# A two-stage residual chain on one core: the recurrence of stage 1 is moved behind its product and LayerNorm 1 ends in another engine

### What is the reference?

```python
ctx = causal_ema(x, tau_ctx)                      # h = alpha*h + x_t along the sequence
wg = sigmoid(concat([x, ctx]) @ Wg.T + bg)        # Wg is 512 x 1024
gated = x * wg
h1 = gelu(x @ Wn1.T + bn1)                        # 128 wide
mod = 0.5 + sigmoid(h1 @ Wn2.T + bn2)             # 2 columns
traces = [causal_ema(gated * mod[..., d], tau[d]) for d in (0, 1)]
temporal = sum_d traces[d] * softmax(blend)[d]
gate = sigmoid(temporal @ Wtemp.T + btemp)
soma = gelu(x @ Wsoma.T + bsoma)
out = (soma * gate) @ Wout.T
x = x + ((out - mean) / sqrt(var + 1e-5) * gamma + beta)
```

### Which lines change?

- The recurrence is linear, so `scan(x) @ Wc` is computed as `scan(x @ Wc)`: the context half of the gate product (`u`) is formed from x_h and x_l, VectorE scans it from the PSUM bank into `ctx_t`, and adds the x half (`v`) to it. The split of ctx into high and low parts is gone. The tanh now works in place in `ctx_t`.
- The blend weights are multiplied in with the modulation, so that the ScalarE `weigh` pass is gone and the blend is a plain addition. ScalarE adds the constant 2 to the modulation rows before they are spread.
- LayerNorm 1: VectorE keeps the statistics, GpSimd works out scale and bias for four tiles at once, and one ScalarE instruction for each tile writes the normalised tile from PSUM. gamma, beta and the residual are applied in stage 2, in a VectorE pass (`y_sum`) on the transposed tiles. Stage 1 stores the transposed x and the normalised tiles in two scratch tensors in place of one, and no longer reads x a second time.
- The low part of x moves from GpSimd to VectorE, the carries of the scans from VectorE to GpSimd.
- TensorE's order in a step is temporal (chunks 0, 1), two transposes, temporal (2, 3), h1, u, v, output, soma, two transposes; u, v and soma rotate over three banks (pt1, pc0, pc1).
- The first block, the last block and the first weights of stage 2 are ordered anew to fit.

```diff
-    x1_tiles = nc.dram_tensor("x1_scratch", (NBLK * TILES, P, E), F32, kind="Internal").ap()
+    n_scratch = nc.dram_tensor("n_scratch", (NBLK, P, TILES, E), F32, kind="Internal").ap()
+    xt_scratch = nc.dram_tensor("xt_scratch", (NBLK, P, NC, BLK), F32, kind="Internal").ap()
...
+        u_bank = [pt[1], pc[0], pc[1], pt[1]]
+        v_bank = [pc[0], pc[1], pt[1], pc[0]]
+        s_bank = [pc[1], pt[1], pc[0], pc[1]]
...
-            def store_x1(j, k):
-                sp.wait_ge(x1_ready, j * TILES + k + 1)
-                sp.dma_start(tile_of(x1_tiles, j, k), x_again[:, k % 2, :]).then_inc(x1_out[k % 2], 16)
+            def store_xt(i):
+                sp.wait_ge(xcopy, i * TILES + TILES)
+                sp.dma_start(block_of(xt_scratch, i), x_t[:, :, :]).then_inc(xt_out, 16)
+            def store_n(j):
+                sp.wait_ge(ln_out, j * TILES + TILES)
+                sp.dma_start(block_of(n_scratch, j), stage_a[:, :, :]).then_inc(n_out, 16)
...
+            def norm1_scale(j):
+                norm_scale(j * 8 + 5, j, ln_mv, ln_rstd)
...
+            def carry_context(i, k):
+                pool.wait_ge(ctx_scan, i * NC + NC)
+                nc.gpsimd.tensor_tensor(carry[:, 0, :], ctx_t[:, :, BLK - 1],
+                                        keep[:, k:k + 1].to_broadcast([P, NC]),
+                                        ALU.mult).then_inc(ctx_carry, 1)
+            def carry_traces(i, m, k):
+                pool.wait_ge(traces, i * (D * NC) + (m + 1) * D)
+                nc.gpsimd.tensor_tensor(carry[:, 1:1 + D, m], stage_b[:, m % 2::2, BLK - 1],
+                                        keep[:, k:k + 1].to_broadcast([P, D]),
+                                        ALU.mult).then_inc(tr_carry, 1)
...
+            def u_chunk(i, m):
+                if m == 1:
+                    after(pe, soma_g, i * NC - 1)
+                if m == 2:
+                    after(pe, soma_g, i * NC)
+                if m == 3:
+                    pe.wait_ge(ctx_scan, i * NC + 1)
+                product(u_bank[m][:, :], of_x(wg_h, wg_l, NC, out_cols(m))).then_inc(u_mm, 1)
...
+            def v_chunk(i, m):
+                if m < 3:
+                    pe.wait_ge(ctx_scan, i * NC + (m + 2))
+                else:
+                    pe.wait_ge(z_sum, i * NC + 1)
+                product(v_bank[m][:, :], of_x(wg_h, wg_l, 0, out_cols(m))).then_inc(v_mm, 1)
+            def soma_chunk(i, m):
+                if m < 3:
+                    pe.wait_ge(z_sum, i * NC + (m + 2))
+                else:
+                    pe.wait_ge(soma_g, i * NC + 1)
+                product(s_bank[m][:, :], of_x(ws_h, ws_l, 0, out_cols(m))).then_inc(soma_mm, 1)
...
-            def step(i):
-                temp_product(i - 1)
-                h1_product(i)
-                soma_product(i, lambda m: mod_product(i) if m == 2 else None)
-                z_product(i)
+            def step_end(i):
+                for m in range(NC):
+                    v_chunk(i, m)
                 for k in range(TILES):
                     out_product(i - 1, k)
-                    turn_x(i + 1, k)
+                for m in range(NC):
+                    soma_chunk(i, m)
+            def step(i):
+                temp_product(i - 1, (0, 1))
+                turn_x(i, 2)
+                turn_x(i, 3)
+                temp_product(i - 1, (2, 3))
+                h1_product(i)
+                u_chunk(i, 0)
+                u_chunk(i, 1)
+                mod_product(i)
+                u_chunk(i, 2)
+                u_chunk(i, 3)
+                step_end(i)
+            def next_x(i):
+                turn_x(i + 1, 0)
+                turn_x(i + 1, 1)
             pe.wait_ge(setup_done, 1)
             for k in range(TILES):
                 turn_x(0, k)
...
             def mod_tanh(i):
                 act.wait_ge(mod_mm, i + 1)
                 nc.scalar.activation(h1[0:D, :], pt[0][0:D, :], ACT.Tanh, bias=col_bn2[0:D, 0:1],
-                                     scale=0.5).then_inc(mod_t, 1)
+                                     scale=0.5).then_inc(mod_raw, 1)
+                act.wait_ge(mod_raw, i + 1)
+                nc.scalar.activation(h1[0:D, :], h1[0:D, :], ACT.Identity, bias=col_two[0:D, 0:1]).then_inc(mod_t, 1)
             def z_tanh(i, m):
-                act.wait_ge(z_mm, i * NC + (m + 1))
-                after(act, temp_lo, i * NC + (m - 1))
-                nc.scalar.activation(tr1[:, m % 2, :], pc[m % 2][:, :], ACT.Tanh, bias=cols["bg"][:, m:m + 1],
+                act.wait_ge(z_sum, i * NC + (m + 1))
+                nc.scalar.activation(ctx_t[:, m, :], ctx_t[:, m, :], ACT.Tanh, bias=cols["bg"][:, m:m + 1],
                                      scale=0.5).then_inc(z_t, 1)
-            def weigh(i, m):
-                act.wait_ge(traces, (i * NC + (m + 1)) * D)
-                act.wait_ge(tr_carry, (i * NC + (m + 1)) * D)
-                nc.scalar.activation(tr0[:, m % 2, :], tr0[:, m % 2, :], ACT.Identity,
-                                     scale=w_blend[:, 0, m:m + 1]).then_inc(weighed, 1)
...
+            def normalise1(j, k):
+                if k == 0:
+                    act.wait_ge(ln_rstd, j + 1)
+                    after(act, n_out, j * 16)
+                nc.scalar.activation(stage_a[:, k, :], pm[k][:, :], ACT.Identity, bias=nbias[:, k:k + 1],
+                                     scale=rstd[:, k:k + 1]).then_inc(ln_out, 1)
...
             def scan_context(i, c):
-                after(dve, ctx_hi, i * NC + (c - 1))
-                after(dve, ctx_lo, i * NC + (c - 1))
-                after(dve, ctx_carry, i * NC + (c - 3))
-                nc.vector.tensor_tensor_scan(ctx_t[:, c % 2, :], alpha[:, 0:1].to_broadcast([P, BLK]), x_t[:, c, :],
+                dve.wait_ge(u_mm, i * NC + (c + 1))
+                if c == 0:
+                    after(dve, ctx_carry, i)
+                nc.vector.tensor_tensor_scan(ctx_t[:, c, :], alpha[:, 0:1].to_broadcast([P, BLK]), u_bank[c][:, :],
                                              carry[:, 0, c:c + 1], ALU.mult, ALU.add).then_inc(ctx_scan, 1)
-            def carry_context(i, c):
-                dve.wait_ge(ctx_scan, i * NC + (c + 1))
-                nc.vector.tensor_scalar(carry[:, 0, c:c + 1], ctx_t[:, c % 2, BLK - 1:BLK],
-                                        keep[:, bass.ds(i + 1, 1)], None, ALU.mult).then_inc(ctx_carry, 1)
-            def split_context(i, c):
-                dve.wait_ge(ctx_hi, i * NC + (c + 1))
-                nc.vector.tensor_tensor(c_l[:, c, :], ctx_t[:, c % 2, :], f32(c_h[:, c, :]),
-                                        ALU.subtract).then_inc(ctx_lo, 1)
...
+            def gate_sum(i, m):
+                if m == 0:
+                    dve.wait_ge(ctx_carry, i + 1)
+                dve.wait_ge(ctx_scan, i * NC + (m + 1))
+                dve.wait_ge(v_mm, i * NC + (m + 1))
+                nc.vector.tensor_tensor(ctx_t[:, m, :], v_bank[m][:, :], ctx_t[:, m, :], ALU.add).then_inc(z_sum, 1)
             def gate_x(i, m):
                 dve.wait_ge(z_t, i * NC + (m + 1))
-                nc.vector.scalar_tensor_tensor(tr1[:, m % 2, :], tr1[:, m % 2, :], 1.0, x_t[:, m, :],
+                nc.vector.scalar_tensor_tensor(ctx_t[:, m, :], ctx_t[:, m, :], 1.0, x_t[:, m, :],
                                                ALU.add, ALU.mult).then_inc(gated, 1)
             def modulate(i, m):
                 dve.wait_ge(gated, i * NC + (m + 1))
                 dve.wait_ge(mod_in, i * 16 + 16)
-                nc.vector.scalar_tensor_tensor(tr0[:, m % 2, :], mod[:, 0, :], 2.0, tr1[:, m % 2, :],
-                                               ALU.add, ALU.mult).then_inc(prods, 1)
-                nc.vector.scalar_tensor_tensor(tr1[:, m % 2, :], mod[:, 1, :], 2.0, tr1[:, m % 2, :],
-                                               ALU.add, ALU.mult).then_inc(prods, 1)
+                after(dve, tr_carry, i * NC + (m - 1))
+                after(dve, temp_lo, i * NC + (m - 1))
+                for d, tr in enumerate((tr0, tr1)):
+                    nc.vector.scalar_tensor_tensor(tr[:, m % 2, :], mod[:, d, :], w_blend[:, d, m:m + 1],
+                                                   ctx_t[:, m, :], ALU.mult, ALU.mult).then_inc(prods, 1)
             def scan_traces(i, m):
-                after(dve, tr_carry, (i * NC + (m - 3)) * D)
                 for d, tr in enumerate((tr0, tr1)):
                     dve.wait_ge(prods, i * (D * NC) + (m * D + d + 1))
                     nc.vector.tensor_tensor_scan(tr[:, m % 2, :], alpha[:, 1 + d:2 + d].to_broadcast([P, BLK]),
-                                                 tr[:, m % 2, :], carry[:, 1 + d, m:m + 1], ALU.mult,
+                                                 tr[:, m % 2, :], carry[:, D - d, m:m + 1], ALU.mult,
                                                  ALU.add).then_inc(traces, 1)
-                for d, tr in enumerate((tr0, tr1)):
```

(228 more changed lines are left out.)

835 lines of the change are left out of this document (340 added, 495 removed).

### What did one profiled run look like?

One profiled execution on the slowest core, in us unless ns is written; L12 is line 12 of the kernel. 1 busy time (PEld: TensorE's weight loads), 2 busy tenths in 40 slices (PEclk: granted clock), 3 DMA queues, 4 the chain that ended last, 5 costly groups with the idle time before them and its releaser, 6 DMA issues. The chain is left out here.

```text
span 830.4 us, 11627 instructions
## 1 busy us (share of the span) xinstructions
PE 779.3 (94%) x3628; PEld 629.9 (76%) x3628; DVE 581.2 (70%) x883; ACT 332.8 (40%) x553; POOL 204.4 (25%) x401
## 2 busy tenths in 40 slices
PE   6989998999899999999999989997999999999997
PEld 5877886787687777777778768775788888888886
DVE  3696695796877878679679579866565656645655
ACT  5535332432423423434334333344635526335331
POOL 2003107107205404313511611835310111100100
PEclk9999999999999999999999999999999999999999
DMA  7211201302302201201221231343321121112102
GB/s 242 76 49 53 76 26 52 102 5 72 101 0 76 76 25 63 85 29 38 64 75 25 51 126 51 102 157 122 115 90 55 57 68 62 64 64 75 38 26 77
DMA packets 38494, 58.39 MB, mean 70 GB/s; under 512 B 10544, under 2 KB 11568, under 8 KB 38464
## 3 DMA queue, kind: packets, MB, share of 16 engines
q1 hardware_dynamic: 38080, 57.48, 21.4%
q0 software_dynamic: 384, 0.53, 0.2%
HBM read 41.19 MB, written 16.81 MB: 70 GB/s over the span
## 5 line engine op out<-in xcount | busy, mean ns | idle before, releaser
L609 PE MATMUL pc<-x_h,wg_h 128*128 128x512 f32 x256 | 102.6, 401 | 0.0
L611 PE MATMUL pc<-x_h,wg_l 128*128 128x512 f32 x256 | 100.7, 393 | 0.0
L610 PE MATMUL pc<-x_l,wg_h 128*128 128x512 f32 x256 | 100.6, 393 | 0.0
L509 POOL TENSOR_TENSOR stage_a<-stage_a,beta_row 128x512 f32<-128x512 f32 x32 | 51.3, 1621 | 116.4 <-DMA stage_a<-in_x_dram 116.3
L1345 DVE TENSOR_TENSOR_SCAN stage_b<-alpha,carry,stage_b 128x512 f32<-128x512 f32 x64 | 79.5, 1284 | 0.0
L1307 DVE SCALAR_TENSOR_TENSOR gate<-gate,soma 128x512 f32<-128x512 f32 x32 | 30.8, 976 | 56.2 <-ACT gate L1001 56.2
L703 PE MATMUL pm<-t_h,wt_h 128*128 128x512 f32 x128 | 52.4, 409 | 14.1 <-DVE stage_a L1400 11.6
L1034 ACT ACTIVATE stage_b<-pc,col_bg 128x512 f32<-128x512 f32 x32 | 22.1, 689 | 107.9 <-PE pc L611 106.8
L1001 ACT ACTIVATE gate<-pm,col_btemp 128x512 f32<-128x512 f32 x32 | 21.6, 689 | 96.3 <-PE pm L705 70.7
L609 PE MATMUL pc<-c_h,wg_h 128*128 128x512 f32 x128 | 50.6, 396 | 6.6 <-DVE c_l L1277 6.6
L611 PEld LDWEIGHTS pc<-x_h,wg_l 128*128 128x128 f32 x256 | 48.4, 189 | 11.0
(11 more groups left out here) (212 smaller groups left out, 1944.2 us busy)
## 6 DMA issues: line engine op xcount, KB each, us to landing
stage_a<-in_x_dram SPq DMA_DIRECT2D x32, 256.0 KB, 3.1
x_scratch<-stage_a SPq DMA_DIRECT2D x32, 256.0 KB, 2.0
x_tok<-x_scratch SPq DMA_DIRECT2D x32, 256.0 KB, 2.7
x_tok<-in_x_dram SPq DMA_DIRECT2D x30, 256.0 KB, 2.7
out_dram<-ctx_t SPq DMA_DIRECT2D x28, 256.0 KB, 2.0
mod<-mod_scratch SPq DMA_DIRECT2D x8, 512.0 KB, 3.6
stage_b<-in_L_cond_weight_dram SPq DMA_DIRECT2D x2, 1024.0 KB, 5.5
stage_a<-in_L_cond_Wsoma_dram SPq DMA_DIRECT2D x1, 1024.0 KB, 9.3
```

Source lines behind the costliest of these rows:

```text
L509: nc.gpsimd.tensor_tensor(x_again[:, k % 2, :], x_again[:, k % 2, :], beta_row[:, :], ALU.add).then_inc(beta_in, 1)
L609: nc.tensor.matmul(acc, ah, bh, start=start and q == 0, stop=False)
L610: nc.tensor.matmul(acc, ah, bl, start=False, stop=False)
L611: last = nc.tensor.matmul(acc, al, bh, start=False, stop=stop and q == n - 1)
```

### How long did it take before?

| | value |
|---|---|
| runs | 827.28, 830.3, 830.43 us |
| the profiled execution: time and span | 830.4 us |
| TensorE busy | 779.3 us (94%) |
| VectorE busy | 581.2 us (70%) |
| ScalarE busy | 332.8 us (40%) |
| GpSimd busy | 204.4 us (25%) |
| HBM read, written | 41.19 MB, 16.81 MB |

### Faster or slower?

New time over old: 0.978, so faster.

The kernel after takes 810.8 us (median of four runs, 808.89 to 812.93) against 830.1 us before: the ratio is 0.978, with a 95% interval of 0.975 to 0.980. The profiled execution took 812.93 us, with a span of 811.1 us.

What follows compares the result with a forecast made beforehand. TensorE was taken to bound both stages, so only its idle time could be won. From 830.3 us, three waits of together 24.0 us go, giving 806.3; 1 us for new waits gives 807 us, range 798 to 819.

Steps and rivals of the forecast that it cites:

- TensorE bounds, its work stays, only idle time can be won: Both stages: TensorE bounds, the change removes no matrix work, so only its 51.1 us of idle time can be won.
- The three waits go: TensorE's waits inside the steps for the LayerNorm pass, low part of context and soma's bank go, together 24.0 us.
- the third reason: Soma's bank: the 5.8 us wait goes because u, v and soma rotate over three banks.
- The second reason: Low part of the context: the 6.6 us wait goes with the split itself.
- The first reason: Temporal product's bank: the 11.6 us LayerNorm wait goes because ScalarE releases four tiles behind the soma product, well ahead.
- A sign: VectorE's context split, counted in the prediction as four passes a block at 0.92 us each.
- The allowance of 1 us for the start and the seam: First block and seam of the stages: 1 us added for short new waits there.
- The feared slower side: VectorE's longer row reaches the temporal product and h1 late by 5 us in seven steps: 842 us; slower by over 0.5%: 0.04.
- The prediction's count of passes: VectorE per block: loses 4 x 0.92 and two times 4 x 0.75 us, gains four passes each at about 0.7 and 0.9.

### Why was the prediction right in its number and wrong in a reason?

The forecast was 807 us (798 to 819) from removing 24.0 us of TensorE's waits; 810.8 us were measured. The waits went as forecast, but the prediction did not name what made them, and its number came near in part by luck.

- **TensorE bounds, its work stays, only idle time can be won.** This held: 3628 matmuls in both, 779.3 us busy before and 777.3 after.
- **The three waits go** (for the LayerNorm pass 11.6 us, the low part of ctx 6.6 us, soma's bank 5.8 us). They did, all of them, and the six full steps became 20.9 us shorter. The sum closes: 22.0 us of the three waits lay in these steps, a wait of 1.9 us for the low part of h1 went too, TensorE's busy time fell by 4.0 us, and new waits for x took 7.0 us.
- **Why they would go.** The step that failed is the third reason, that the wait for soma's bank goes "because u, v and soma rotate over three banks". With the three banks put into the kernel before, alone, it took 829.4 us for 831.3, and the wait had only moved on to the low part of h1 (from 1.9 to 10.6 us). With two banks put back into the kernel after it took 813.3 us, within the noise of 810.8. The second reason, that the wait for the low part of ctx goes with the split, names a way but not the cause: it also went, with the split in place, when only GpSimd's additions of beta were left out. The first reason, that the LayerNorm wait goes because ScalarE now frees the tiles early, was not tested alone.
- **The main cause of the measured time.** The change takes full-size elementwise passes off GpSimd (its busy time fell from 204.4 to 101.4 us), and the prediction counted no effect of GpSimd on VectorE. In the kernel before, these passes (beta and the low part of x) run beside VectorE passes on the path to TensorE and stretch them: two gate passes took 2.71 us in place of 1.30, the low part after them 1.78 in place of 0.69. TensorE waited at the end of that chain. With the beta passes alone left out of the kernel before, and order, banks, scan and LayerNorm untouched, it took 804.4 us for 831.3: its six full steps took 373.2 us for 393.9, where the kernel after has 373.0. That the two agree so closely is chance, as a step of the one still held a wait of about 1.4 us for LayerNorm and a step of the other one of about 1.2 us for x. A sign stood in the rows of the prediction: the low part of ctx was put at a mean of 0.92 us, and the same pass took 0.68 us when no GpSimd pass ran beside it.
- **What the new order does.** With spare GpSimd passes put beside the gates of the kernel after, the gate passes were stretched much as before (2.40 and 1.78 us) and the steady step stayed at 62.3 us. So in the old order the absence of the beta passes is enough, and the new order bears them at the gates without a longer step. How the gain is shared between the two inside the change is not determined: the passes put back gave only half of the stretching, and that kernel's median was 815.9 us, 5 us above the kernel after. How much of the LayerNorm wait went through its ScalarE pass and how much through the shorter VectorE passes was not taken apart; with all large GpSimd passes gone from the kernel before it was still 5.8 of its 11.6 us.
- **The allowance of 1 us for the start and the seam** was the sum's badly sized term, in both directions: the start lost 8.8 us (4.9 of idle time, 3.8 of matmuls slowed by a granted clock down to 0.61 behind a wait of 3.6 us), and the seam won 6.8. At the seam the beta passes had cost time by their place in GpSimd's order: two of them waited for a DMA, the LayerNorm scale stood behind them, and VectorE was idle for 7.0 us. Without the beta passes this wait was 0.3 us and the seam took 46.0 us for 53.4; the kernel after took 46.6.
- **What was not foreseen** is the wait for x tiles inside the steps, 7.0 us in six waits. Put behind the loads of x, the 1 MB store of the normalised tiles let the kernel after run in 800.0 us. Luck kept the forecast near: the start's loss of 8.8 us and the seam's gain of 6.8 us nearly cancel, and the steps gave 20.9 us for the 24.0 us forecast because gains that were not counted made up for most of the wait for x.
- **The feared slower side**, VectorE late at the temporal product, did not come: VectorE was busy 41.8 us in a step of 62.2, where it had been busy 50.9 of 65.4. The prediction's count of passes comes to 3.3 us less in a block (3.7 and 6.0 us go, 2.8 and 3.6 us come); 9.1 us were measured, as it left out the carries of the scans (2.1 us in a block) and the stretching.

### What carries over to other kernels?

Before a wait is put down to banks or to order, look at the mean duration of the passes ahead of it against their shortest: where VectorE passes of one shape take 0.69 us in one place and 1.8 in another, look for what GpSimd does at that moment, and try the kernel without it first. Look also at what a pass in an engine's queue waits for: what stands behind it waits too. A third bank or an earlier issue only moves a wait along when the engine behind it is late. In a queue that is worked in order, put a large store that nobody waits for behind the small loads that feed the bounding engine.

### What did the runs show of the hardware?

- A scan or a two-input pass of VectorE that reads SBUF was stretched from 1.28 to 2.15 us and from 0.69 to up to 1.8 us by GpSimd passes beside it; GpSimd's pair took 3.45 us beside them in place of 2.56. A VectorE pass with one input in PSUM beside such a pair kept its 0.69 us.
- TensorE's busy time in a step (272 or 273 recorded matmuls) was 61.35 us in the kernel before, 60.98 after and 60.55 with the store moved. A removed wait gave somewhat more than its row said; why was not looked into.
